# The mask of the attention scores added by TensorE in the accumulation instead of by VectorE, with a new order of steps

## Chip, cores and metric

The kernel runs on one core of a Trainium2 chip. The metric is the device time of one launch in microseconds; lower is better. Nothing is exchanged with other cores.

## The reference, cut to what matters

One transformer layer over 16 sequences of 256 rows of 256 values, in float32: a layer norm, attention with 16 heads of 16 and a mask, a residual, a second layer norm, a gated feed-forward whose three weights are rebuilt from control points, a residual.

```python
scores = jnp.einsum('bihd,bjhd->bhij', q, k) * scale
idx = jnp.arange(s)
mask = idx[None, :] - idx[:, None] > WINDOW // 2      # 16 columns ahead at most
scores = jnp.where(mask[None, None, :, :], -jnp.inf, scores)
attn = jax.nn.softmax(scores, axis=-1)
out = jnp.einsum('bhij,bjhd->bihd', attn, v).reshape(b, s, d)
...
gate_w = spline_reconstruct(gate_cp, INTER, HIDDEN)   # INTER 1024, HIDDEN 256
inter = jax.nn.silu(gate) * up
return jnp.einsum('bsi,hi->bsh', inter, down_w)
```

## The kernel before, in words

Two sequences make a turn; there are 8 turns (`TURNS`). A step is a triple of a kind, a turn and a number, and each engine walks the same list `STEPS` and carries out its own part of each step. The list is not worked out by a scheduler: `steps_of_turn` gives each kind a first time, a gap and a count, `steps_of_start` does the same for the steps that come once, and `all_steps` (L123 to L127) adds turn x `PERIOD` and sorts. Only the order that comes out counts; the times themselves are nowhere waited for. Each engine is strictly in this order, and semaphores carry the dependences.

The kinds, in the course of one turn: `x` loads two sequences; `la`, `lb` are the first layer norm (statistics and normalising on VectorE, a power on GpSimd between them); `zt` transposes on TensorE; `qk` makes queries and keys, as a high part (a copy on ScalarE) and a low part (a subtraction on VectorE); `ld` spreads these by DMA into `QM` and `KS`, so that a head needs 63 or 64 rows of the array and two heads stand one above the other; `s1` makes the scores of two heads, from which only the row maximum is wanted; `mt` transposes the maxima, and a DMA puts them into `QM` as one more row; `sc` makes the scores again, transposed and with the maximum subtracted, for the exponential on ScalarE (`exp`) and two selections on GpSimd that put zeros where the mask is; `v`, `av` make the values and the product with them; `ot`, `on`, `wo` turn, divide and project; `ma`, `mb`, `z2` are the second layer norm; `ga`, `up`, `ic` the gated layer; `dn`, `y` the last product and the store. In each turn there are 16 `s1`, 16 `sc`, 8 `av`, 8 `ga`, 8 `up` and 8 `dn`. The feed-forward of turn t stands in the list among the attention of turn t+1 and t+2.

`s1` (TensorE L638) is four matmuls with 63 rows of the array each: columns 0 to 143 of the pair for the first 128 queries, two heads one above the other, then 256 columns for the second 128 queries. VectorE then adds the mask in place in PSUM (L522: one instruction over 128x512, the four blocks of 128x128 in which an edge of the mask lies, two for each head, with the table `UP` of -1e30 and 0 in bfloat16), waits for its own addition (`masked`), and takes the maximum with two instructions (L529, 288 and 512 elements a row). `sc` (L654) is four matmuls with 64 rows each and the same numbers of columns.

PSUM: four single banks (`ring`) go round among `zt`, `qk`, `v`, `mt`, `av`, `ot`, `on`, `wo`, `z2`, `ga`, `up`, `dn`; two pairs of banks (`pair`) go round among `s1`, `sc` and `ws`. `places` gives each step the place that has been free longest, so that a step of the second group waits until the last but one of that group has been read out (`emptied`: `s1` by the maximum, `sc` by the exponential, `ws` by a sum).

`ws` comes 12 times at the start only: it rebuilds 512 columns of the feed-forward weights with two float32 matmuls (L612) with 32 rows of the array each (shown as four records a chunk). Chunks 0 to 7 alternate between gate and up, in different row groups, and TensorE makes two chunks together, at the odd one of the two; chunks 8 to 11 are made singly. VectorE then multiplies and adds (L485, L487), ScalarE copies, GpSimd subtracts.

All DMAs are issued by SyncE in the order of the list: `ld` three and three of 128 KB, `mt` two, `xr`, `x`, `y`.

The order on TensorE in a steady turn, from the first `s1` of turn 4 (turn in brackets):

```
s1_0(4) sc8(3) ga3 on0 up3 s1_1 sc9 ga4 wo0 s1_2 sc10 up4 ga5 s1_3 sc11 up5 av4 s1_4 ga6 sc12 up6 s1_5 sc13 ga7 av5
s1_6 sc14 up7 s1_7 sc15 av6 mt0 dn0 av7 dn1 ot2 ot3 v0 v1 s1_8 sc0(4) dn2 on1 zt0(5) s1_9 sc1 dn3 zt1 wo1 s1_10 sc2
dn4 qk0 av0 s1_11 sc3 dn5 qk1 s1_12 sc4 dn6 qk2 z20 av1 s1_13 sc5 z21 qk3 dn7 s1_14 sc6 ga0(3) av2 s1_15 sc7 up0 ga1
mt1 up1 av3 ga2 ot0 ot1 up2
```

Of the kernel before, what the change touches and what calls it, by code (L numbers as in the profile page):

```python
# [9 lines left out]
BF16 = mybir.dt.bfloat16  # L10
# [27 lines left out]
DMA = 16  # L38
# [53 lines left out]
PERIOD = 62.31  # L92


def steps(table):

    return [(what, n + by * i, at + gap * i) for what, n, count, by, at, gap in table for i in range(count)]


def steps_of_start():  # L100
    return steps([("raw", 0, 1, 1, -91.31, 0), ("split", 0, 1, 1, -55.65, 0), ("tap", 0, 1, 1, -49.59, 0),
                  ("ws", 0, 4, 2, -41.41, 4.8), ("ws", 1, 4, 2, -41.38, 4.8),
                  ("ws", 8, 4, 1, 24.34, 3.35)])


def steps_of_turn():
    return steps([("x", 0, 1, 1, -84.0, 0), ("la", 0, 2, 1, -69.76, 0.02), ("lb", 0, 2, 1, -64.33, 1.95),
# [13 lines left out]


def all_steps():  # L123

    out = [(at, what, 0, n) for what, n, at in steps_of_start()]
    out += [(t * PERIOD + at, what, t, n) for t in range(TURNS) for what, n, at in steps_of_turn()]
    return [i[1:] for i in sorted(out, key=lambda i: i[0])]  # L127
# [611 lines left out]
```

## Time and profile before

| | us |
|---|---|
| median of three runs | 689.33 |
| lowest and highest | 685.73, 689.99 |
| the profiled execution, its own time | 689.99 |
| its span, first to last instruction | 688.3 |

The profile is of one execution. A time in it counts from the start of the span. Two records of one engine may overlap, since matmuls are pipelined: the duration of a matmul is from its issue to its modelled end, and what a matmul takes away from its engine is read from the distance between the starts. PE is TensorE's matmuls, PEld its loads of weights, DVE is VectorE, ACT is ScalarE, POOL is GpSimd. PEclk is the granted clock as a share of 2.4 GHz, so 0.50 is 1.2 GHz.

### The profile page before, as it was taken

The numbers are of one execution on the slowest core, as the hardware profiler recorded it, in microseconds if no ns is written. First come the engines' busy times: TensorE is split into PE (matmuls) and PEld (weight loads), VectorE is DVE, ScalarE is ACT, GpSimd is POOL, SyncE is SP. The second block draws the span as 40 slices with busy tenths as digits, with TensorE's granted clock in tenths as the row PEclk, the third lists the DMA queues.
The fourth block names the chain that finished last, engine by engine and source line by source line (L and its number), as shares of the span: only waits on it lengthen the run. The fifth ranks groups of instructions, "written<-read, shape, count | busy, mean of one in ns | idle before, by whom it ended". The sixth has DMA issues, their size and how long they took to land.

```text
span 688.3 us, 12013 instructions
## 1 busy us (share of the span) xinstructions
PE 618.8 (90%) x4560; PEld 471.4 (68%) x4560; DVE 482.6 (70%) x956; ACT 265.8 (39%) x448; POOL 202.6 (29%) x244
## 2 busy tenths in 40 slices
PE   1554888799999999999999999999999999999987
PEld 0422633576769776887778777877787769777867
DVE  6557765779787779777878787769868776751440
ACT  1220431335453444344544444344444443453130
POOL 5041221322351134212521244124412341243140
PEclk9955875579999999999999999999999999999999
DMA  8240020211130122112211212121302130100000
GB/s 252 74 145 1 19 75 16 93 49 61 48 113 29 62 78 92 48 62 78 93 48 63 79 50 91 49 83 40 108 31 77 34 108 18 39 10 1 32 0 31
DMA packets 42728, 42.69 MB, mean 62 GB/s; under 512 B 4112, under 2 KB 42096, under 8 KB 42352
## 3 DMA queue, kind: packets, MB, share of 16 engines
q1 hardware_dynamic: 42672, 41.93, 18.6%
q8 instruction: 37, 0.61, 0.4%
q14 instruction: 19, 0.16, 0.1%
HBM read 12.29 MB, written 4.19 MB: 24 GB/s over the span
## 4 chain that ended last, share of the span: by engine, by line
PE 77%; DVE 17%; issue 2%; ACT 2%; DMA 1%; POOL 0%; POOLq 0%; DVEq 0%; ACTq 0%
PE ring L585 12%; PE ring L587 10%; PE ring L586 10%; PE ring L592 8%; PE ring L593 7%; PE ring L594 7%; PE pair L638 6%; DVE M L529 6%; PE ring L662 5%; PE pair L612 4%; DVE pair L522 4%; PE pair L654 3%; PE ring L579 3%; PE ring L669 2%; DVE GU L560 1%
## 5 line engine op out<-in xcount | busy, mean ns | idle before, releaser
L529 DVE TENSOR_REDUCE M<-pair 128x2 f32<-128x288 f32 (+1 forms) x256 | 135.3, 571 | 4.4
L431 ACT ACTIVATE P<-pair 128x800 f32<-128x800 f32 x128 | 107.1, 837 | 72.8 <-PE pair L654 72.1
L387 POOL TENSOR_TENSOR IN<-GU,IN 128x512 fp32r<-128x512 f32 x64 | 82.1, 1284 | 130.3 <-ACT IN L392 130.3
L585 PE MATMUL ring<-YT,WGUh 128*128 128x512 f32 x256 | 111.3, 435 | 0.2 <-DVE YT L469 0.2
L522 DVE TENSOR_TENSOR pair<-pair,UP 128x512 f32<-128x512 f32 x128 | 88.8, 694 | 21.9 <-PE pair L638 21.9
L587 PE MATMUL ring<-YT,WGUl 128*128 128x512 f32 x256 | 101.5, 396 | 0.0
L586 PE MATMUL ring<-YT,WGUh 128*128 128x512 f32 x256 | 101.1, 395 | 0.0
L379 POOL TENSOR_SCALAR_AFFINE_SELECT P<-P 128x448 f32<-128x448 f32 x64 | 37.3, 582 | 215.0 <-ACT P L431 215.0
L638 PE MATMUL pair<-KS,QM 63*128 63x144 f32 (+1 forms) x512 | 68.4, 348 | 19.2 <-DVE M L529 13.7
L592 PE MATMUL ring<-WD,IN 128*128 128x256 f32 x256 | 78.1, 305 | 4.6 <-POOL IN L387 4.6
L560 DVE SCALAR_TENSOR_TENSOR GU<-GU,ring 128x512 f32<-128x512 f32 x64 | 43.9, 687 | 53.7 <-ACT GU L455 53.3
L638 PEld LDWEIGHTS pair<-KS,QM 63*128 63x128 f32 x512 | 41.4, 200 | 58.3 <-DVE M L529 26.5
L593 PE MATMUL ring<-WD,IN 128*128 128x256 f32 x256 | 73.4, 287 | 0.0
L594 PE MATMUL ring<-WD,IN 128*128 128x256 f32 x256 | 73.4, 287 | 0.0
L455 ACT ACTIVATE GU<-ring 128x512 f32<-128x512 f32 x64 | 38.3, 598 | 86.5 <-PE ring L587 86.5
L662 PE MATMUL ring<-P,V 128*32 128x256 f32 (+1 forms) x1024 | 60.3, 356 | 0.0
L585 PEld LDWEIGHTS ring<-YT,WGUh 128*128 128x128 f32 x256 | 48.0, 188 | 15.7 <-issue 2.0
L592 PEld LDWEIGHTS ring<-WD,IN 128*128 128x128 f32 x256 | 49.3, 193 | 10.7 <-issue 7.9
L587 PEld LDWEIGHTS ring<-YT,WGUl 128*128 128x128 f32 x256 | 48.2, 188 | 11.6
L586 PEld LDWEIGHTS ring<-YT,WGUh 128*128 128x128 f32 x256 | 48.5, 189 | 7.2
L654 PE MATMUL pair<-QM,KS 64*128 64x256 f32 (+1 forms) x512 | 48.1, 267 | 2.3 <-DVE W L487 2.3
L593 PEld LDWEIGHTS ring<-WD,IN 128*128 128x128 f32 x256 | 49.7, 194 | 0.2
(79 smaller groups left out, 1026.0 us busy)
## 6 DMA issues: line engine op xcount, KB each, us to landing
KS<-QKS SPq DMA_DIRECT2D x96, 128.0 KB, 2.1
QM<-X SPq DMA_DIRECT2D x48, 128.0 KB, 2.1
QM<-QKS SPq DMA_DIRECT2D x48, 128.0 KB, 2.1
X<-x SPq DMA_DIRECT2D x8, 512.0 KB, 3.9
X<-x SPq DMA_DIRECT2D x16, 256.0 KB, 2.8
out<-X SPq DMA_DIRECT2D x16, 256.0 KB, 2.2
OVER<-over SPq DMA_DIRECT2D x1, 1024.0 KB, 13.1
TAP<-points SPq DMA_DIRECT2D x1, 768.0 KB, 9.0
```

Of the source, the lines that this page charges most:

```text
L387: nc.gpsimd.tensor_tensor(IN[:, n, 1, :], GU[:, n % 2, :], IN[:, n, 0, :].bitcast(F32), ALU.subtract).then_inc(in_low, 1)
L431: nc.scalar.activation(P[:, g % 2, 2 * (n % 2):2 * (n % 2) + 2, :], pair(what, t, n)[:, :, 0:SW], ACT.Exp, scale=SCALE).then_inc(exp_done, 1)
L522: tt(edge, edge, UP[:].rearrange("p (i j) -> p i j", i=2).unsqueeze(1).broadcast_to([128, 2, 2, 128]), ALU.add).then_inc(masked, 1)
L529: i = nc.vector.tensor_reduce(out=M[:, s, it, :].rearrange("p (a k) -> p a k", a=2)[:, :, p], in_=pair(what, t, n)[:, :, cols], axis=AX.X, ...
L585: mm(b[:], wh[:, kb], act[:, 0, kb, :], start=kb == 0, stop=False)
L586: mm(b[:], wh[:, kb], act[:, 1, kb, :], start=False, stop=False)
L587: i = mm(b[:], wl[:, kb], act[:, 0, kb, :], start=False, stop=kb == KB - 1)
L592: mm(b, act(k, 0), w[:, k, 0:D], start=first and k == 0, stop=False, skip_group_check=True)
L593: mm(b, act(k, 0), w[:, k, D:2 * D], start=False, stop=False, skip_group_check=True)
L594: i = mm(b, act(k, 1), w[:, k, 0:D], start=False, stop=False, skip_group_check=True)
L638: i = mm(pr[:, a, c:c + w], QM[r, s, p, it * 128:(it + 1) * 128], KS[r, s, p, 0:w], start=it == 0, stop=it == 1, skip_group_check=True)
L662: i = mm(bk[32 * hl:32 * hl + 32, S - w:S], V[:, n // NG * 2 + jt, n % NG * 4 + hl, :, :].rearrange("p a c -> p (a c)"), P[:, n % 2, hl, c ...
```

## The change

The addition on VectorE goes. `s1` on TensorE gets two more matmuls, one for each head of the pair, with an identity in bfloat16 (`IDB`, a new input of 32 KB) as weights and `UP` as the moving operand, 256 columns each in two pieces, accumulated onto the scores; they use all 128 rows of the array. TensorE and not VectorE now waits for the table, once. The tables of times are others, and so the order of the list is another. `ws` is no longer made two chunks at a time: chunks 0 to 3 are gate, 4 to 7 up, 8 to 11 down, each is made singly, and their places in the list are spread up to the middle of turn 0.

```diff
-PERIOD = 62.31
+PERIOD = 62.0
...
-                  ("ws", 0, 4, 2, -41.41, 4.8), ("ws", 1, 4, 2, -41.38, 4.8),
-                  ("ws", 8, 4, 1, 24.34, 3.35)])
...
-    return steps([("x", 0, 1, 1, -84.0, 0), ("la", 0, 2, 1, -69.76, 0.02), ("lb", 0, 2, 1, -64.33, 1.95),
...
-                  ("s1", 0, 8, 1, -30.71, 3.03), ("mt", 0, 2, 1, -7.48, 32.64),
-                  ("v", 0, 2, 1, -0.83, 1.0), ("s1", 8, 8, 1, 0.91, 2.95),
-                  ("sc", 0, 8, 1, 0.93, 2.95), ("av", 0, 4, 1, 9.46, 5.66),
...
-                  ("sc", 8, 8, 1, 31.62, 3.03), ("on", 0, 2, 1, 31.89, 33.26),
...
+    table = [("x", 0, 1, -70.2, 0), ("la", 0, 2, -62.2, 3.4), ("lb", 0, 2, -57.5, 2.25),
+             ("zt", 0, 2, -53.5, 0.19), ("qk", 0, 4, -45.4, 3.0), ("ld", 0, 2, -40.2, 3.16),
+             ("s1", 0, 8, -25.9, 2.48), ("ld", 2, 2, -8.5, 6.19), ("mt", 0, 2, -7.3, 30.57),
+             ("v", 0, 2, -3.4, 2.97), ("sc", 0, 8, -0.4, 3.31), ("s1", 8, 8, 5.8, 2.39),
+             ("av", 0, 4, 7.4, 7.44), ("sc", 8, 8, 30.0, 3.93), ("ot", 0, 2, 32.4, 0.59),
+             ("xr", 0, 2, 37.9, 11.59), ("on", 0, 2, 38.0, 31.28), ("av", 4, 4, 39.2, 7.25),
+             ("wo", 0, 2, 41.3, 30.92), ("ma", 0, 2, 41.8, 32.5), ("mb", 0, 2, 44.1, 31.5),
+             ("ot", 2, 2, 67.2, 0.21), ("z2", 0, 2, 75.6, 3.69), ("ga", 0, 8, 82.2, 3.68),
+             ("up", 0, 8, 84.8, 3.83), ("ic", 0, 8, 87.6, 3.47), ("dn", 0, 8, 121.5, 2.9),
+             ("y", 0, 2, 133.2, 8.72)]
...
+    out += [(-70, "raw", 0, 0), (-51, "split", 0, 0), (-47, "tap", 0, 0)]
+    out += [((-33, -30.5, -28)[u] if u < 3 else -27 + 6.5 * (u - 2), "ws", 0, u) for u in range(CHUNKS)]
...
-                    sp.dma_start(UP[:], upper).then_inc(mask_loaded, DMA)
+                    for dst, src in ((IDB, identb), (UP, upper)):
+                        sp.dma_start(dst[:], src).then_inc(mask_loaded, DMA)
...
                     dve.wait_ge(s1_made, nth("s1", t, n))
-                    edge = pair(what, t, n)[:, :, AHEAD:AHEAD + 384].rearrange("p a (i j) -> p a i j", j=128)[:, :, 0:3:2, :]
-                    tt(edge, edge, UP[:].rearrange("p (i j) -> p i j", i=2).unsqueeze(1).broadcast_to([128, 2, 2, 128]),
-                       ALU.add).then_inc(masked, 1)
-                    dve.wait_ge(masked, nth("s1", t, n))
...
-                elif what == "ws" and (n % 2 or n >= 8):
+                elif what == "ws":
                     pe.wait_ge(tapped, 1)
-                    us = (n - 1, n) if n < 8 else (n,)
...
+                    m, j = divmod(n, 4)
                     for part in range(2):
...
+                        i = mm(pair(what, t, n)[:, part, :], ROWS[32 * m:32 * m + 32, part, :],
+                               TAP[32 * m:32 * m + 32, j * 512:(j + 1) * 512], start=True, stop=True)
+                    i.then_inc(ws_made, 1)
...
+                    if n == 0 and t == 0:
+                        pe.wait_ge(mask_loaded, 2 * DMA)
                     pr = pair(what, t, n)
                     for it, c, w in ((0, 0, W0), (1, W0, S)):
                         for a in range(2):
                             r = slice(STACK * a, STACK * a + STACK - 1)
-                            i = mm(pr[:, a, c:c + w], QM[r, s, p, it * 128:(it + 1) * 128], KS[r, s, p, 0:w],
-                                   start=it == 0, stop=it == 1, skip_group_check=True)
+                            mm(pr[:, a, c:c + w], QM[r, s, p, it * 128:(it + 1) * 128], KS[r, s, p, 0:w],
+                               start=it == 0, stop=False, skip_group_check=True)
+                    for a in range(2):
+                        i = mm(pr[:, a, AHEAD:AHEAD + 384].rearrange("p (i j) -> p i j", j=128)[:, 0:3:2, :],
+                               IDB[:], UP[:].rearrange("p (i j) -> p i j", i=2), start=False, stop=True,
+                               skip_group_check=True)
                     i.then_inc(s1_made, 1)
```

The order on TensorE in a steady turn of the changed kernel, from the same step:

```
s1_0(4) sc10(3) on0 up4 s1_1 ga5 av4 s1_2 wo0 sc11 up5 ga6 s1_3 sc12 up6 ga7 s1_4 av5 s1_5 up7 sc13 s1_6 s1_7 sc14
av6 mt0 sc15 v0 dn0 av7 v1 sc0(4) dn1 sc1 dn2 ot2 ot3 s1_8 dn3 sc2 on1 av0 s1_9 zt0(5) zt1 dn4 sc3 wo1 s1_10 dn5 sc4
s1_11 z20 av1 dn6 s1_12 sc5 qk0 z21 s1_13 dn7 sc6 qk1 s1_14 ga0(3) av2 s1_15 qk2 sc7 up0 mt1 ga1 qk3 up1 ga2 av3 sc8
up2 ga3 ot0 ot1 sc9 up3 ga4
```

## Rows read from the trace of the kernel before

**Rows 1.** The page, part 1: busy time, share of the span, instructions.

```profile
PE 618.8 (90%) x4560; PEld 471.4 (68%) x4560; DVE 482.6 (70%) x956; ACT 265.8 (39%) x448; POOL 202.6 (29%) x244
```

**Rows 2.** Windows from one stretch of the order to the next; first line: columns.

```profile
core 0: us, PE busy (x) PEld busy (x) DVE busy (x) ACT busy (x) POOL busy (x), PEclk, DMA share, GB/s
30.75:74.72 43.97, 25.32 (x90) 13.85 (x90) 29.04 (x57) 5.70 (x10) 11.57 (x10) 0.53 0.21 70
74.72:95.78 21.06, 15.40 (x146) 10.54 (x145) 17.67 (x30) 11.79 (x19) 4.27 (x8) 0.99 0.13 44
95.78:148.32 52.54, 44.48 (x220) 25.89 (x220) 30.78 (x65) 12.28 (x20) 12.28 (x16) 0.52 0.20 64
...
220.04:291.74 71.70, 70.55 (x566) 55.51 (x565) 56.45 (x117) 31.83 (x54) 22.37 (x28) 1.00 0.21 68
```

**Rows 3.** Waits of PE, 148.32 to 578.38 us: total, times, longest.

```profile
PE ring L644 <- DVE M L529: 5.9, 6, 1.0
```

**Rows 4.** Groups by line, shapes apart, whole span: the mask and the maximum.

```profile
L522 DVE TENSOR_TENSOR pair<-pair,UP 128x512 f32<-128x512 f32 x128 | 88.8, 694 | 21.9 <-PE pair L638 21.9
L529 DVE TENSOR_REDUCE M<-pair 128x2 f32<-128x512 f32 x128 | 87.3, 682 | 0.0
...
L529 DVE TENSOR_REDUCE M<-pair 128x2 f32<-128x288 f32 x128 | 58.8, 459 | 4.4
```

**Rows 5.** Timeline of PE: `s1` and `sc` together between full-height matmuls.

```profile
356.69 0.28 PE L594 MATMUL ring<-WV,ZT 128*128 128x256 f32 x1
356.90 0.50 PE L638 MATMUL pair<-KS,QM 63*128 63x144 f32 x4
357.24 0.35 PE L654 MATMUL pair<-QM,KS 64*128 64x256 f32 x4
357.51 0.39 PE L592 MATMUL ring<-WD,IN 128*128 128x256 f32 x1
357.74 0.28 PE L593 MATMUL ring<-WD,IN 128*128 128x256 f32 x1
357.86 0.28 PE L594 MATMUL ring<-WD,IN 128*128 128x256 f32 x1
```

**Rows 6.** Timeline of PE: `sc` alone between full-height matmuls.

```profile
410.07 0.39 PE L586 MATMUL ring<-YT,WGUh 128*128 128x512 f32 x1
410.31 0.40 PE L587 MATMUL ring<-YT,WGUl 128*128 128x512 f32 x1
410.63 0.45 PE L654 MATMUL pair<-QM,KS 64*128 64x256 f32 x4
411.02 0.50 PE L585 MATMUL ring<-YT,WGUh 128*128 128x512 f32 x1
411.36 0.39 PE L586 MATMUL ring<-YT,WGUh 128*128 128x512 f32 x1
```

**Rows 7.** Timeline of PEld around the steps of rows 5.

```profile
356.58 0.19 PEld L594 LDWEIGHTS ring<-WV,ZT 128*128 128x128 f32 x1
356.90 0.30 PEld L638 LDWEIGHTS pair<-KS,QM 63*128 63x128 f32 x4
...
357.51 0.19 PEld L592 LDWEIGHTS ring<-WD,IN 128*128 128x128 f32 x1
```

**Rows 8.** Timeline of PE, 30 to 100 us: weight chunks, `s1`, `v`.

```profile
35.60 3.78 PE L612 MATMUL pair<-TAP,ROWS 32*128 32x512 f32 x8 [2.87 <-DVE W L487]
...
65.60 0.80 PE L638 MATMUL pair<-KS,QM 63*128 63x144 f32 x4 [0.90 <-DVE M L529]
...
69.69 0.41 PE L593 MATMUL ring<-WV,ZT 128*128 128x256 f32 x1
69.90 0.41 PE L594 MATMUL ring<-WV,ZT 128*128 128x256 f32 x1
...
95.78 3.78 PE L612 MATMUL pair<-TAP,ROWS 32*128 32x512 f32 x4 [1.71 <-DVE M L529]
```

**Rows 9.** Waits of PE, 0 to 148.32 us: the largest for a maximum.

```profile
PE pair L638 <- DVE M L529: 12.2, 11, 1.6
```

More of the change, by code:

```diff
@@ L87, in spline_tables @@
             over.astype(np.float32))
-PERIOD = 62.31
[L95 to L101, printed above, removed]
-                  ("ws", 0, 4, 2, -41.41, 4.8), ("ws", 1, 4, 2, -41.38, 4.8),
-                  ("ws", 8, 4, 1, 24.34, 3.35)])
-def steps_of_turn():
-    return steps([("x", 0, 1, 1, -84.0, 0), ("la", 0, 2, 1, -69.76, 0.02), ("lb", 0, 2, 1, -64.33, 1.95),
[13 rows of a table removed]
+PERIOD = 62.0
+def steps_of_turn():
+    table = [("x", 0, 1, -70.2, 0), ("la", 0, 2, -62.2, 3.4), ("lb", 0, 2, -57.5, 2.25),
[9 rows of a table added]
+    return [(what, n + i, at + gap * i) for what, n, count, at, gap in table for i in range(count)]
 def all_steps():
-    out = [(at, what, 0, n) for what, n, at in steps_of_start()]
-    out += [(t * PERIOD + at, what, t, n) for t in range(TURNS) for what, n, at in steps_of_turn()]
+    out = [(t * PERIOD + at, what, t, n) for t in range(TURNS) for what, n, at in steps_of_turn()]
+    out += [(-70, "raw", 0, 0), (-51, "split", 0, 0), (-47, "tap", 0, 0)]
+    out += [((-33, -30.5, -28)[u] if u < 3 else -27 + 6.5 * (u - 2), "ws", 0, u) for u in range(CHUNKS)]
     return [i[1:] for i in sorted(out, key=lambda i: i[0])]
@@ L172, with build @@
 BEFORE = {**RING_BEFORE, **PAIR_BEFORE}
-def build(nc, x, wqk, wv, wo, points, powers, rows, over, ident, upper, out):
+def build(nc, x, wqk, wv, wo, points, powers, rows, over, ident, identb, upper, out):
     ctx = ExitStack()
@@ L184, in build @@
         ID = sb("ID", [128, 128])
+        IDB = sb("IDB", [128, 128], BF16)
         UP = sb("UP", [128, 256], BF16)
@@ L277, in raw @@
             return RAW[:, i * KB * D:(i + n) * KB * D].rearrange("p (k c) -> p k c", k=KB)
-        def chunk(u):
-            return (u % 2, u // 2) if u < 8 else (2, u - 8)
         def spline_part(u, part):
-            m, j = chunk(u)
+            m, j = divmod(u, 4)
             if m < 2:
@@ L288, in spline_over @@
         def spline_over(u):
-            m, j = chunk(u)
+            m, j = divmod(u, 4)
             if m < 2:
@@ L603, in _ @@
                     pe.wait_ge(ident_loaded, DMA)
-                elif what == "ws" and (n % 2 or n >= 8):
+                elif what == "ws":
                     pe.wait_ge(tapped, 1)
-                    us = (n - 1, n) if n < 8 else (n,)
-                    if n < 8 and BEFORE.get((what, t, n - 1)):
-                        pe.wait_ge(*emptied(BEFORE[what, t, n - 1]))
+                    m, j = divmod(n, 4)
                     for part in range(2):
-                        for u in us:
-                            m, j = chunk(u)
-                            i = mm(pair(what, t, u)[:, part, :], ROWS[32 * m:32 * m + 32, part, :],
-                                   TAP[32 * m:32 * m + 32, j * 512:(j + 1) * 512], start=True, stop=True)
-                            if part:
-                                i.then_inc(ws_made, 1)
+                        i = mm(pair(what, t, n)[:, part, :], ROWS[32 * m:32 * m + 32, part, :],
+                               TAP[32 * m:32 * m + 32, j * 512:(j + 1) * 512], start=True, stop=True)
+                    i.then_inc(ws_made, 1)
                 elif what == "zt":
@@ L728 @@
         "ident": np.eye(128, dtype=np.float32),
+        "identb": np.eye(128, dtype=ml_dtypes.bfloat16),
         "upper": np.concatenate([upper, np.zeros((128, AHEAD)), upper[:, :J1]], axis=1).astype(ml_dtypes.bfloat16),
```

4 lines of the change are left out of this document (1 added, 3 removed), and 9 rows, old and new, of the table PERIOD.

## The prediction

> **What bounds the kernel now.** I read the page's busy shares first, then the windows by stretch, then TensorE's waits, and last single steps in the timeline. TensorE is busy for 90% of the span and VectorE for 70% [rows 1]. The shares mix stretches, so the windows decide. From 148.32 us to 578.38 us the kernel repeats itself: six turns in 430.1 us, 71.7 us each. In one of them TensorE is busy for 70.55 of 71.70 us at the full clock, VectorE for 56.45 [rows 2]. So a steady turn is as long as TensorE's own queue. What it waits there is small: over six turns 5.9 us for the last maximum ahead of `mt` [rows 3], about 1 us a turn. The start is different. Between 30.75 and 74.72 us TensorE is busy for 25.3 of 44.0 us at 0.53 of the clock, and up to 148.32 us the clock is low except in one stretch of 21 us [rows 2]; TensorE waits there for VectorE's chain of mask and maximum, 12.2 us in 11 waits [rows 9].
>
> The question is therefore what an `s1` costs TensorE before and after. That VectorE is given back 88.8 us [rows 4] is worth at most what TensorE waits for it.
>
> **Part 1, what goes.** 128 additions of 694 ns leave VectorE [rows 4]. In the steady turns they lie beside TensorE's work; of the wait ahead of `mt`, 5.9 us [rows 3], I give back 4: it is for the chain of mask and maximum, and 0.7 us less of it removes most of 1.0 us in each of six turns. VectorE gets no later anywhere, and what is late next is TensorE itself.
>
> **Part 2, the columns of the mask.** The trace has no bfloat16 matmul of 256 columns. The nearest are those of the other formats with 256 columns and 128 rows: start to start 0.12 us at full clock (357.74 to 357.86) [rows 5] and 0.21 us at half clock (69.69 to 69.90) [rows 8]. Two for each `s1` are 0.24 us at full clock, 0.42 at half. From 148.32 us on there are 104 of the 128 `s1`, so 104 x 0.24 = 25.0 us, all in the queue that sets the end. Ends: at best the two fill time that the array idles anyway when it goes from 63 rows back to 128 (0.2 us, below) and net 0.04; at worst they run at the 0.24 us of a 512-column matmul (410.07 to 410.31) [rows 6], 0.48 a step. I take 0.24, as the nearest row has the same columns and rows.
>
> **Part 3, the visits to the half-height array.** This is the larger term. An ordinary matmul's weights are loaded beside the one before. Around an `s1` they are not: the last load of the old kind starts at 356.58, the next only at 356.90, and on the way back at 357.51, at the very start of its matmul [rows 7]. The timeline gives the price. `s1` with `sc` behind it, from the start of L594 at 356.69 to that of L593 at 357.74, is 1.05 us, of which two ordinary spacings of 0.12 are not theirs: 0.81 us for both [rows 5]. `sc` alone, from 410.31 to 411.36, is 1.05 us, less two ordinary spacings, which I take at 0.23 (the 0.24 there is rounded): 0.59 us [rows 6]. `s1` alone has the same columns, so two separate visits are 1.18 us, and one more visit costs 1.18 - 0.81 = 0.37 us.
>
> How many visits there are comes from the tables, by adding turn x period to each time and sorting. Before, `s1` and `sc` start 0.02 apart in one half of the turn and 0.9 apart in the other with almost equal gaps (2.95 and 2.95, 3.03 and 3.03), so 15 of 16 `s1` have their `sc` right behind them: 17 visits a turn for 32 steps. After, the gaps are 2.48 and 2.39 against 3.31 and 3.93, and the order shows four `s1` with an `sc` behind. Those four do not help either, since the mask's full-height matmuls now stand between the two. Only two places remain at which an `s1` follows an `sc` directly: 30 visits a turn. That is 13 more in each of six turns, 78, and 3 more in the rest up to the end: 81 x 0.37 = 30.0 us. The way back from `s1` is counted once, at the mask instead of at the next step. Bounds: if the bfloat16 weights cost nothing at the way back, each `s1` is 0.2 us cheaper (357.51 to 357.74 is 0.11 over the ordinary spacing, and 356.69 to 356.90 is 0.09 over it); if another change of format costs once more what `sc` pays at its exit, 0.1 us dearer.
>
> By the Trainium skill, "TensorE: Matmul & The Clock Gate", section "Weight-path perf modes — Fast Weight Load (FWL) and DoubleRow", a load of 128 columns that is not float32 takes a faster path, about twice as fast as measured there. The float32r loads here show 0.19 us each [rows 7]; if the exposed load at the mask took half, 128 `s1` would be some 12 us cheaper in all, an estimate from that page and these rows, and the total 746. No row before has such a load.
>
> **Part 4, the new order.** Pairs are handed on strictly in turn, so a step waits for the last but one. In the new order `sc13, s1_6, s1_7, sc14, av6, mt0` stand close: `s1_7` needs the exponential of `sc13`, `sc14` the maximum of `s1_6`, `av6` the selections behind `sc13`, `mt` the maximum of `s1_7`. With 0.87 us for an `s1` (0.59 + 0.24, and some), 0.59 for `sc` and 1.14 us for the two maxima [rows 4], each is short by 0.2 to 0.4 us at worst. I put 0.3 us a turn, 2 us in all. On ScalarE `v0` now stands ahead of `av7` and its copy waits for that product; behind it are only copies with slack. On SyncE `x` stands between two `ld` and ahead of `mt`; its load waits for the one before, which is issued long before `mt`, so nothing is behind. The other reorderings I cost at nothing, since TensorE's queue covers them.
>
> **Part 5, the start.** The first 8 chunks are made in 8 times 3.78 us at half clock instead of 4 times (a single chunk takes as long as two together [rows 8]), which adds 4 x 3.78 = 15.1 us of TensorE; 8 masks add 3.4 and 7 visits some 3.5. Against it stand 18.7 us in which TensorE is idle between 30.75 and 74.72 [rows 2]: two chunks together take both pairs away and let it wait 2.87 us for VectorE's four operations [rows 8], while single chunks alternate. One `s1` behind the other goes every 1.69 us because of the mask and the maximum on VectorE, with 0.90 us of wait [rows 8]; that wait nearly goes. Laid out step by step this comes to +3 us, with two `sc` already made.
>
> Turn 0, from 74.72 to 148.32 us: 16 masks at half clock are 6.7 us; 12 more visits at about 0.5 us (between 0.37 and twice that) are 6; of the waits of rows 9 some 6 go. And the clock. Before, it rises at about 74 us, after the long row of `v` and its 24 full-height matmuls, and stays up for the 21 us in which `qk` follows [rows 2]. In the new order a chunk stands between `v0` and `v1`, and chunks stand among the `qk`; in the stretch from 95.78 us the clock was low although TensorE was busy for 44.5 of 52.5 us, chunks among it [rows 2]. If it stays low there, TensorE's 15.4 busy us grow by up to 15, partly into 5.7 us of idle, so by 10; at an even chance 5. Together 6.7 + 6 - 6 + 5 = 12 us.
>
> The extra DMA of 32 KB is issued ahead of `UP`, long before the first `s1`, at no cost.
>
> **The sum.** Against the profiled execution, 689.99 us with 1.7 us around its span and 0.7 above the median of 689.33: 25.0 (columns) + 30.0 (visits) - 4 (waits given back) + 2 (hand-offs) + 3 (start) + 12 (turn 0) = +68, so 758 us. A steady turn goes from 71.7 to 71.7 + 16 x 0.24 + 13 x 0.37 - 0.7 + 0.3 = 79.9 us.
>
> **Rivals.** (a) Only the columns count. The array would overlap the way to and from half height with what the mask's loads do, so more visits cost nothing. For it: within `s1` the loads of both heads overlap. Against it: rows 7 and the difference of rows 5 and 6. Then the 30 and the visits' 9.5 of the start go: 25 - 4 + 2 + 5.5 = +28.5, about 719 us.
>
> (b) The new order opens waits. The place is the hand-off of the pairs in the middle of the turn and `ga`'s loop through ScalarE, VectorE and GpSimd; with 1.5 to 3 us a turn of waiting more than I put, and the clock low all through turn 0, it is 18 for the six turns, 5 for the clock and as much again for turn 0, +30 on top: 788 us. For it: the times of the table do not fit a TensorE that takes 80 us for a period of 62. Against: every engine but TensorE has over 15 us of slack in a turn.
>
> (c) Faster. The chain from `s1` over mask and maximum to the next holder of the pair is what TensorE really follows, and 0.7 us less of it in each of 128 steps lets everything close up. What can come back are the waits, 5.9 us steady, 12.2 at the start and the idle between the chunks [rows 3, 9, 2]. It decides only if an `s1` costs TensorE less than some 30/128 = 0.23 us more, so if the mask hides wholly in the turn of the array. Then the 30 come back and the start's 12 of masks and clock stay: 690 - 30 + 12 = 672 us. Against: TensorE is busy in 98% of a steady turn.
>
> **Chances.** My forecast 0.74, (a) 0.13, (b) 0.10, (c) 0.03. The range runs from 718, where (a) lies and where each `s1` is 0.2 us cheaper at its way back (758 - 26) together with a visit at half its price (another 16), to 788, which takes the clock low in turn 0 (+5), 0.1 us more an `s1` (+13) and 2 us a turn of waits (+12). About 1% is what a measurement can tell here: faster 0.03, within 1% 0.02, slower 0.95.
>
> **What the new profile should show.** A steady turn of 79 to 81 us, with TensorE still busy 98% of it and VectorE down to about 45 us a turn; L522 gone; 256 mask matmuls, starting 0.12 us apart in each `s1`, the first after a gap. `sc` behind `s1` no longer 0.34 us after it. The waits ahead of `mt` shorter. The granted clock low for most of 33 to 150 us. I am wrong if a steady turn is below 76 us (the visits or the mask are cheaper than I read) or above 83 (the order waits), or if the first steady turn starts before 150 us or after 180.

## The result and the profile after

| | before | changed |
|---|---|---|
| median, us | 687.72 (4 runs) | 719.28 (4 runs) |
| lowest and highest | 685.73, 689.99 | 716.72, 721.96 |
| profiled execution, its own time | 689.99 | 714.97 |
| its span | 688.3 | 713.2 |

The change makes the kernel slower: the ratio is 1.0458, with a 95% interval of 1.04 to 1.0516. The forecast was 758 us, a loss of 68; the loss is 31.6 us by the medians and 24.9 us by the two spans that the profile lets one compare, since the profiled execution is the shortest of the changed kernel and the longest of the kernel before. One run of x13 below, 725.70 us, was in a slower state and is left out of that kernel's median. The direction held, the time lies just inside the range, and the size is less than half of what was forecast.

The page of the changed kernel, part 1; it answers to [rows 1].

```profile
PE 672.5 (94%) x4816; PEld 493.4 (69%) x4816; DVE 411.2 (58%) x828; ACT 263.6 (37%) x448; POOL 201.8 (28%) x244
```

256 more matmuls, 128 fewer instructions on VectorE. The windows from one `s1_8` (the first of the second eight `s1`) to the next say where the time went; the numbers behind the span are busy us of PE, PEld, DVE, ACT and POOL, then PEclk. They answer to [rows 2].

```profile
30.14:69.66 39.52, 37.62 (x116) 16.91 (x115) 23.13 (x45) 7.66 (x14) 11.18 (x11) 0.64 0.23 81
69.66:133.60 63.94, 56.96 (x399) 33.85 (x398) 39.41 (x79) 22.83 (x40) 16.05 (x22) 0.82 0.20 65
133.60:205.52 71.92, 70.52 (x539) 51.55 (x538) 45.80 (x99) 32.25 (x55) 23.74 (x31) 1.00 0.18 62
205.52:283.53 78.01, 77.61 (x599) 58.85 (x598) 47.35 (x101) 31.73 (x54) 22.27 (x29) 1.00 0.19 62
...
595.56:713.20 117.64, 108.61 (x759) 88.91 (x758) 51.27 (x97) 35.95 (x61) 30.75 (x33) 0.97 0.06 19
```

With the same boundaries before (`s1_8` at 74.72, 148.32, 213.50 and then every 71.7 us up to 572.0, read from TensorE's timeline), the difference of 24.9 us splits into four parts:

| stretch | before, us | changed, us | difference | forecast |
|---|---|---|---|---|
| up to `s1_8` of turn 1 | 148.3 | 133.6 | -14.7 | +15 |
| turn 1 to 2 | 65.2 | 71.9 | +6.7 | +8.2 |
| five turns up to turn 7 | 5 x 71.7 | 5 x 78.0 | +31.6 | +41 |
| from there to the end | 116.3 | 117.6 | +1.3 | +3 |

The last two columns show the step that failed: the start. It was forecast to grow by 15 us and shrank by 14.7, and that alone is 30 of the 43 us. The prediction's own sign of being wrong, a first steady turn before 150 us, is there. The 14.7 are flattered by the choice of executions: the 6.7 us between 31.6 and 24.9 are spread from run to run, and if all of it lies in the start, two median runs differ there by some 8 us. The steady turns do not vary so: in either kernel's profile the five agree to 0.04 us. One reading of mine also has to be mended: I took 578.38 us for `s1_8` of turn 7, but it is `s1_10`. The six turns before are one of 65.2 us and five of 71.7 us, not six of 71.7.

The start, TensorE's timeline of the changed kernel from 36 us; it answers to [rows 8]. A bracket is the idle time ahead and its releaser; L616 is `s1`, L619 the mask, L636 `sc`.

```profile
36.56 0.80 PE L616 MATMUL pair<-KS,QM 63*128 63x144 f32 x4
37.29 0.61 PE L619 MATMUL pair<-UP,IDB 128*128 128x256 bf16 x2
38.13 0.80 PE L616 MATMUL pair<-KS,QM 63*128 63x144 f32 x4 [0.23 <-DVE W L474]
...
39.40 0.80 PE L616 MATMUL pair<-KS,QM 63*128 63x144 f32 x4
```

One `s1` follows another after 1.27 us without a wait (38.13 to 39.40), where it was 1.69 us with 0.90 us of waiting, at the same 1.2 GHz (a granted clock of 0.50). TensorE is busy for 37.6 of 39.5 us here. From 0 us up to `s1_8` of turn 1 it is busy 95.7 of 148.3 us before and 105.3 of 133.6 us after: 9.6 us more busy, and 24.3 us less idle. Its waits for a maximum went from 19.5 us to 2.7 there (12.2 ahead of `s1`, 4.4 ahead of chunks and 2.9 ahead of `mt` before), and those for VectorE's sums of the chunks from 12.0 to 2.9. Of the kernel before, beside [rows 9], and of the changed one:

```profile
PE pair L612 <- DVE M L529: 4.4, 2, 2.7
PE ring L644 <- DVE M L529: 2.9, 2, 2.7
```

```profile
PE pair L616 <- DVE M L510: 2.3, 2, 1.8
PE ring L626 <- DVE M L510: 0.4, 1, 0.4
```

The steady part, TensorE's timeline of the changed kernel: an `s1` with its mask alone, then one with `sc` behind it:

```profile
408.18 0.40 PE L568 MATMUL ring<-YT,WGUl 128*128 128x512 f32 x1
408.50 0.50 PE L616 MATMUL pair<-KS,QM 63*128 63x144 f32 x4
408.93 0.39 PE L619 MATMUL pair<-UP,IDB 128*128 128x256 bf16 x2
409.08 0.47 PE L566 MATMUL ring<-YT,WGUh 128*128 128x512 f32 x1
409.39 0.40 PE L567 MATMUL ring<-YT,WGUh 128*128 128x512 f32 x1
...
416.71 0.40 PE L568 MATMUL ring<-YT,WGUl 128*128 128x512 f32 x1
417.04 0.50 PE L616 MATMUL pair<-KS,QM 63*128 63x144 f32 x4
417.47 0.39 PE L619 MATMUL pair<-UP,IDB 128*128 128x256 bf16 x2
417.80 0.45 PE L636 MATMUL pair<-QM,KS 64*128 64x256 f32 x4
418.18 0.50 PE L566 MATMUL ring<-YT,WGUh 128*128 128x512 f32 x1
418.51 0.39 PE L567 MATMUL ring<-YT,WGUh 128*128 128x512 f32 x1
```

Read as in [rows 5, 6], from the matmul ahead to the second behind, less two spacings of 0.23: the three together take 416.71 to 418.51, so 1.34 us, where `s1` and `sc` took 0.81; `s1` and mask alone take 408.18 to 409.39, so 0.75 us. `sc` alone remains at 0.59 (1.34 - 0.75). The mask thus costs 0.16 us a step, not 0.24. The loads beside it are the likely reason. PEld of the changed kernel at the first of these places:

```profile
408.50 0.30 PEld L616 LDWEIGHTS pair<-KS,QM 63*128 63x128 f32 x4 [0.37 <-issue]
408.93 0.11 PEld L619 LDWEIGHTS pair<-UP,IDB 128*128 128x128 bf16 x2
409.05 0.19 PEld L566 LDWEIGHTS ring<-YT,WGUh 128*128 128x128 f32 x1
```

The two bfloat16 loads together take 0.11 us (94 to 98 ns each), against 0.19 us for one of float32r, and the load on the way back to full height is now the short one. The Trainium skill ("TensorE: Matmul & The Clock Gate", "Weight-path perf modes — Fast Weight Load (FWL) and DoubleRow") states that a load of 128 weights in a type that is not FP32 takes a faster path, measured at about twice the speed; the trace agrees for bfloat16, at 96 ns against the 188 of float32r.

### The profile page after: what moved, and what is told of

Its sections match the earlier page's. It is cut to its first block, busy times and chain, and to the rows that moved or that the text cites. A ratio compares the mean times of both kernels' runs of the same rounds, so it can differ in the third digit from the quotient of the medians.

```text
span 713.2 us, 12397 instructions
## 1 busy us (share of the span) xinstructions
PE 672.5 (94%) x4816; PEld 493.4 (69%) x4816; DVE 411.2 (58%) x828; ACT 263.6 (37%) x448; POOL 201.8 (28%) x244
## 4 chain that ended last, share of the span: by engine, by line
PE 89%; DVE 5%; ACT 2%; issue 1%; POOL 1%; DMA 1%; POOLq 0%; ACTq 0%; DVEq 0%
PE ring L566 12%; PE ring L567 10%; PE ring L568 10%; PE ring L644 8%; PE ring L573 8%; PE pair L616 7%; PE ring L574 6%; PE ring L575 6%; PE pair L636 6%; PE pair L619 5%; PE pair L589 4%; PE ring L560 3%; PE ring L651 2%; ACT P L418 2%; DVE X L495 1%
## 5 line engine op out<-in xcount | busy, mean ns | idle before, releaser
L566 PE MATMUL ring<-YT,WGUh 128*128 128x512 f32 x256 | 107.9, 421 | 0.1
L567 PE MATMUL ring<-YT,WGUh 128*128 128x512 f32 x256 | 101.5, 396 | 0.0
L616 PE MATMUL pair<-KS,QM 63*128 63x144 f32 (+1 forms) x512 | 67.4, 344 | 7.9 <-DVE M L510 3.2
L616 PEld LDWEIGHTS pair<-KS,QM 63*128 63x128 f32 x512 | 41.3, 200 | 43.2 <-issue 27.1
L636 PE MATMUL pair<-QM,KS 64*128 64x256 f32 (+1 forms) x512 | 58.4, 309 | 1.1 <-ACT P L418 0.9
L636 PEld LDWEIGHTS pair<-QM,KS 64*128 64x128 f32 x512 | 38.8, 189 | 29.0 <-issue 12.6
L546 DVE TENSOR_TENSOR GU<-GU,ring 128x512 f32<-128x512 f32 x64 | 43.8, 685 | 21.8 <-PE ring L568 20.4
L573 PEld LDWEIGHTS ring<-WD,IN 128*128 128x128 f32 x256 | 49.5, 193 | 6.2 <-issue 4.9
```

The costliest lines, as they stand in the source:

```text
L566: mm(b[:], wh[:, kb], act[:, 0, kb, :], start=kb == 0, stop=False)
L567: mm(b[:], wh[:, kb], act[:, 1, kb, :], start=False, stop=False)
L573: mm(b, act(k, 0), w[:, k, 0:D], start=first and k == 0, stop=False, skip_group_check=True)
L616: mm(pr[:, a, c:c + w], QM[r, s, p, it * 128:(it + 1) * 128], KS[r, s, p, 0:w], start=it == 0, stop=False, skip_group_check=True)
L636: i = mm(pr[:, a, c:c + w], KS[r, s, p, jt * 128:(jt + 1) * 128], QM[r, s, p, S - w:S], start=jt == 0, stop=jt == 1, skip_group_check=True)
```

## The experiments

Each kernel ran on one chip beside the kernel before. In the tables, "turn 1" is the start of `s1_8` of turn 1, "turn" the steady time from one `s1_8` to the next, both from the profiled execution; the median and the ratio, which is against the kernel before, are over all runs. At the start one profile can lie several us off its kernel's median, and the text says where that matters.

**Which part of the change does what.** Three parts can be set one by one: the place of the mask, the order of the turn, and the chunks (in twos or singly). Four kernels:

x1, the mask alone, on the kernel before:

```diff
-                    tt(edge, edge, UP[...]..., ALU.add).then_inc(masked, 1)
-                    dve.wait_ge(masked, nth("s1", t, n))
...
+                    for a in range(2):
+                        i = mm(pr[:, a, AHEAD:AHEAD + 384]..., IDB[:], UP[:]..., start=False, stop=True,
+                               skip_group_check=True)
```

> The kernel before with the mask moved to TensorE and nothing else: old order, chunks made in twos. Visits to the half-height array go from 17 to 32 a turn, since the mask's full-height matmuls part every s1 from its sc. Theory A (a steady turn is TensorE's queue; 0.16 to 0.24 us for a mask pair, 0.37 us for a visit): turn of 71.7 us grows by 15 x 0.37 + 16 x (0.16 to 0.24) less 1.0 of waits = 7.1 to 8.4 us, to 79 to 80 us, longer than the 78.0 of the changed kernel. Theory B (the visits cost little, the new order itself makes the turn longer): 71.7 + 16 x 0.2 = 75 us. For the start: if the changed kernel's early first s1_8 of turn 1 (133.6 instead of 148.3 us) comes from the mask leaving VectorE, it is near 138 here; if it comes from the single chunks, it is 146 to 150. Total by A 735 to 745 us.

x2, the changed kernel with exactly these lines the other way:

> The changed kernel with the mask back on VectorE: new order, single chunks. Visits 26 a turn (six places at which s1 and sc touch) against 17 before. Theory A: 71.7 + 9 x 0.37 = 75.0 us a turn, plus up to 2 us of waits because the new order spaces s1 more closely than the mask and the maximum allow. Theory B (visits cost nothing): 71.7 us, plus the same waits. The start: by single chunks alone s1_8 of turn 1 comes at 138 us, if it was the mask's leaving at 146 or later. Total by A 700 to 710 us.

x3, the kernel before with single chunks:

```diff
-                  ("ws", 0, 4, 2, -41.41, 4.8), ("ws", 1, 4, 2, -41.38, 4.8),
-                  ("ws", 8, 4, 1, 24.34, 3.35)])
+                  ("ws", 0, 3, 1, -38.0, 2.5), ("ws", 3, 9, 1, -25.5, 6.5)])
...
+                elif what == "ws":
```

> The kernel before with only the chunks changed: made singly, alternating between the two pairs, and spread from the end of qk to the middle of turn 0; mask on VectorE, old order of the turn. Theory C (the start was won by single chunks, because VectorE works on one chunk while TensorE makes the next): s1_8 of turn 1 at 136 to 142 us instead of 148.3, steady turn unchanged at 71.7 us, total 678 to 684 us. Theory D (it was won by the mask leaving VectorE's chain): within 2 us of 148.3 and a total of 688 to 692 us, or later, since a single chunk costs TensorE as much as two together.

x4, the changed kernel with chunks in twos:

```diff
-    out += [((-33, -30.5, -28)[u] if u < 3 else -27 + 6.5 * (u - 2), "ws", 0, u) for u in range(CHUNKS)]
+    out += [((-33, -30.5, -28, -23)[u // 2] + u % 2 * 0.03 if u < 8 else 23.04 + 3.35 * (u - 8), "ws", 0, u)
+            for u in range(CHUNKS)]
...
+                elif what == "ws" and (n % 2 or n >= 8):
```

> The changed kernel with the chunks made in twos again, at the places they had before relative to s1 and sc of turn 0: mask on TensorE, new order of the turn. Theory C: the start gets longer by 8 to 12 us, s1_8 of turn 1 at 142 to 146 us instead of 133.6, total 723 to 728 us. Theory D: s1_8 of turn 1 stays at 132 to 136 us and the total at 715 to 719. The steady turn stays at 78.0 us by both.

| kernel | mask on | order | chunks | turn 1 | turn | median | ratio, 95% interval |
|---|---|---|---|---|---|---|---|
| before | VectorE | old | twos | 148.3 | 71.7 | | |
| x1 | TensorE | old | twos | 138.9 | 78.9 | 725.59 | 1.0533 (1.0499 to 1.0566) |
| x2 | VectorE | new | single | 149.4 | 79.3 to 80.5 | 739.30 | 1.0717 (1.0669 to 1.0766) |
| x3 | VectorE | old | single | 155.0 | 71.7 | 696.59 | 1.0114 (1.0081 to 1.0147) |
| x4 | TensorE | new | twos | 131.2 | 78.0 | 711.29 | 1.0328 (1.0291 to 1.0365) |
| changed | TensorE | new | single | 133.6 | 78.0 | 719.28 | 1.0458 (1.04 to 1.0516) |

My theory C, that single chunks won the start, fell: they lose time with either place of the mask, 6.7 us (x3 against before) and 2.4 us (changed against x4) by the profiles, 7.1 and 8.0 us by the medians. x4 came 0.8 us earlier than either theory allowed, and its median is 3.7 us below both. What wins the start is the mask's leaving VectorE: 9.4 us with nothing else changed (x1, whose profiled execution is at its median). My total for x1 was too high by 10 to 20 us for the same reason. With the new order and single chunks it is 15.8 us (changed against x2), of which up to 10 may be spread: x2's profiled execution, 745.22 us, is its longest, the changed kernel's its shortest. The new order wins 7.7 us at the start with the mask on TensorE (x4 against x1) and 5.6 with it on VectorE (x2 against x3).

x2 went against my expectation in the steady turn, 79 to 80.5 us and not 75 to 77, and so in the total, 739.30 us and not 700 to 710. The windows of one turn of x2 and of x1, columns as above:

```profile
306.79:386.06 79.27, 75.31 (x565) 57.78 (x565) 56.88 (x117) 31.70 (x54) 22.32 (x29) 0.98 0.18 61
```

```profile
288.05:366.94 78.89, 78.33 (x597) 58.28 (x596) 46.36 (x100) 31.95 (x54) 22.35 (x28) 1.00 0.19 61
```

TensorE of x2 stands still for 4.0 us a turn, and the granted clock is not always full. Over two turns its waits for the maximum are:

```profile
PE pair L618 <- DVE M L514: 3.3, 4, 1.2
PE pair L634 <- DVE M L514: 3.3, 2, 1.7
```

By its order x2 has 25 visits a turn, not the 26 put down before the run: seven times one step of `s1` or `sc` follows another. Eight more visits than before are 3.0 us of the 8; most of the rest is such waits, 3.7 us a turn. So the new order does not fit the long chain of mask and maximum, as the old order fits it with waits only ahead of `mt`. With the mask on TensorE the new order is the better of the two by 0.9 us a turn (78.0 against 78.9).

**The price of a visit.** x5 and x6 give the mask's matmuls 64 rows, so that there is no way back to full height between `s1` and `sc`. x5 is on the changed kernel, x6 on the kernel before:

```diff
-                    for a in range(2):
-                        i = mm(pr[:, a, AHEAD:AHEAD + 384]..., IDB[:], UP[:]..., start=False, stop=True, ...)
+                    for h in range(2):
+                        for a in range(2):
+                            r = slice(STACK * a, STACK * (a + 1))
+                            i = mm(pr[:, a, AHEAD:AHEAD + 384]..., IDB[r, :], UP[r, :]..., start=False, stop=h == 1, ...)
```

> The changed kernel with the mask's matmuls at half height: four of 256 columns and 64 rows each, two at a time side by side, so as much of TensorE's time in columns as two at full height, but no way back to full height before an sc. (The second half of the identity is the first again, so half of the queries get no mask in the maximum; the time is that of a full mask.) Visits fall from 30 to 26 a turn. Theory A (0.37 us a visit): 78.0 - 4 x 0.37 = 76.5 us a turn, or up to 77.5 if the four matmuls cost 0.24 us instead of the 0.16 seen. Theory B (visits free, each matmul costs): 78.0 us or more. Turn 0: if full-height masks are what holds the granted clock up there (0.82 against 0.65), the clock falls back to about 0.7 and s1_8 of turn 1 comes near 138 us instead of 133.6; if not, it stays. Total 708 to 714 us.

> The kernel before (old order, chunks in twos) with the mask on TensorE at half height, as in x5: half of the queries without a mask in the maximum. s1, mask and sc stay in one visit, 17 a turn. Theory A: against x1 (78.9 us a turn, 32 visits) 15 visits of 0.37 us go and the columns stay, 0.16 to 0.24 us a step: 73.3 to 74.6 us. Theory B: 78.9 us as in x1. Total by A 690 to 698 us.

| kernel | visits a turn | turn 1 | turn | median | ratio, 95% interval |
|---|---|---|---|---|---|
| x1 | 32 | 138.9 | 78.9 | 725.59 | 1.0533 (1.0499 to 1.0566) |
| x6 | 17 | 140.2 | 75.0 | 697.55 | 1.0122 (1.0091 to 1.0153) |
| changed | 30 | 133.6 | 78.0 | 719.28 | 1.0458 (1.04 to 1.0516) |
| x5 | 25 | 137.4 | 78.05 | 717.33 | 1.0417 (1.0388 to 1.0445) |

A step in x6, TensorE's timeline:

```profile
407.40 0.39 PE L583 MATMUL ring<-YT,WGUl 128*128 128x512 f32 x1
407.72 0.50 PE L636 MATMUL pair<-KS,QM 63*128 63x144 f32 x4
408.06 0.39 PE L641 MATMUL pair<-UP,IDB 64*128 64x256 bf16 x4
408.21 0.43 PE L658 MATMUL pair<-QM,KS 64*128 64x256 f32 x4
408.57 0.50 PE L581 MATMUL ring<-YT,WGUh 128*128 128x512 f32 x1
408.90 0.40 PE L582 MATMUL ring<-YT,WGUh 128*128 128x512 f32 x1
```

The three steps take 1.50 - 0.46 = 1.04 us in one visit, 0.30 us less than at full height (1.34). The mask itself costs 0.23 us here (1.04 - 0.81), since it is four matmuls, two side by side; at full height 0.16. So one visit saved is worth 0.30 + 0.07 = 0.37 us, the price of the prediction. Whole turns give a little less: x1 less x6 is 3.9 us, with 16 x 0.07 = 1.1 for the dearer masks 5.0 us for 15 visits, 0.33 each. The 0.59 that the prediction took for an `s1` alone was `sc`'s; in x2 it is 0.62 (TensorE's timeline, 327.97 to 329.05, less two spacings), which would put the mask at 0.13 and a visit at 0.40, so each price is good to some 0.03 us. Put into a turn: x1 should be 15 x 0.37 + 16 x 0.16 = 8.1 us above the 71.7, less about 1 us of waits that go: 78.8, measured 78.9. x6: 16 x 0.23 = 3.7, less as much: 74.4, measured 75.0, which is 0.4 us above my range. The changed kernel: 13 x 0.37 + 16 x 0.16 - 1 = +6.4, measured +6.3. Theory B, that visits are free, is out. x5 came 0.5 us above the top of what I expected. It has 25 visits and not 26, so five fewer should give 1.9 us and dearer masks take 1.1, which leaves 77.3 against 78.05. The timelines show two reasons. An `s1` with its mask and nothing joined to it takes 0.86 us in x5 (below: 411.68 to 413.00, less two spacings) against 0.75, so where no step joins it the half-height mask costs 0.11 us more and not 0.07. And two of the five visits lie in the group `sc13 s1_6 s1_7 sc14`, which with its neighbours takes 3.86 us in both kernels, since TensorE waits in it for an exponential (0.33 us in the changed kernel, 0.42 in x5).

```profile
411.68 0.40 PE L568 MATMUL ring<-YT,WGUl 128*128 128x512 f32 x1
412.00 0.50 PE L616 MATMUL pair<-KS,QM 63*128 63x144 f32 x4
412.34 0.39 PE L621 MATMUL pair<-UP,IDB 64*128 64x256 bf16 x4
412.67 0.50 PE L566 MATMUL ring<-YT,WGUh 128*128 128x512 f32 x1
413.00 0.40 PE L567 MATMUL ring<-YT,WGUh 128*128 128x512 f32 x1
```

**The start: the clock or the chain?** The granted clock between the first two `s1_8` is 0.65 before, 0.75 in x1 and 0.82 in the changed kernel. So either the mask's full-height matmuls hold up the clock (theory E), or a shorter chain on VectorE makes the start denser and the clock follows (theory F). x9 moves the mask of turn 0 alone, x10 has it on both engines in turn 0, x11 on neither (the maxima of turn 0 are then taken without a mask); all on the kernel before.

```diff
+                    if t:                     # x10: always
                         edge = ...
                         tt(edge, edge, UP[...]..., ALU.add).then_inc(masked, 1)
-                        dve.wait_ge(masked, nth("s1", t, n))
+                        dve.wait_ge(masked, nth("s1", t, n) - 2 * NP)
...
+                    if t == 0:                # x11: never
+                        for a in range(2):
+                            i = mm(pr[:, a, AHEAD:AHEAD + 384]..., IDB[:], UP[:]..., start=False, stop=True, ...)
```

> The kernel before with the mask on TensorE for the 16 s1 of turn 0 only, and on VectorE from turn 1. If the start is won by the mask's place there (x1: s1_8 of turn 1 at 138.9 instead of 148.3), it comes at 139 to 142 us here, and with the old 65.2 and 71.7 us a turn behind it the total is 681 to 683 us: faster than both kernels by about 1% and 5%. If x1's gain was of the masks of turn 1 that stand in that stretch, it stays at 146 to 148 and 688.

> The kernel before with turn 0 masked twice, on TensorE as in x9 and on VectorE as before; all later turns as before. VectorE's chain is as long as before, TensorE has the mask's full-height matmuls. Theory E (the start is won by a higher granted clock, which the full-height matmuls hold up): granted clock in the stretch from 74.7 to 148.3 us up from 0.65 to 0.75, s1_8 of turn 1 at 142 to 146 us. Theory F (it is won by 0.7 us less of VectorE's chain in each of the 16 steps): the clock may rise, but s1_8 comes later than before, at 150 to 156 us, since every link of the chain gets 0.5 us longer. Total by E 682 to 686, by F 691 to 698 us.

> The kernel before with no mask in the maxima of turn 0 (neither on VectorE nor on TensorE; the selections behind the exponential stay), later turns as before. Theory F (length of VectorE's chain per s1 decides the start): s1_8 of turn 1 at 133 to 138 us, earlier than the 140.1 of x9, with a granted clock at or above its 0.73 in the 70 us before. Theory E (the full-height mask matmuls hold the clock up): the clock falls back to 0.65 and s1_8 is not earlier than in x9. Total by F 674 to 680 us.

x12 and x13 are the same on the changed kernel, mask of turn 0 on both engines and on neither:

> The changed kernel with turn 0 masked on VectorE as well, so that both engines carry it. Theory F: the gain of the new order at the start needs the short chain, so s1_8 of turn 1 goes back from 133.6 to 145 to 150 us and the granted clock from 0.82 to about 0.68. Theory E: the clock stays at 0.8 and s1_8 comes at 137 to 141 us. Steady turns 78.0 us. Total by F 725 to 730, by E 717 to 721.

> The changed kernel with no mask in the maxima of turn 0, on neither engine. Theory F: as short a chain as in the changed kernel and less for TensorE: s1_8 of turn 1 at 126 to 131 us, granted clock at 0.78 or more. Theory E: without the full-height matmuls the clock falls to 0.65 to 0.7 and s1_8 comes at 134 us or later. Steady turns 78.0 us. Total by F 706 to 711 us.

| base | mask of turn 0 on | first `s1_8` | turn 1 | clock between them | median |
|---|---|---|---|---|---|
| before | VectorE | 74.7 | 148.3 | 0.65 | |
| before | both (x10) | 74.6 | 151.1 | 0.67 | 692.95 |
| before | TensorE (x9) | 70.5 | 140.1 | 0.73 | 681.73 |
| before | neither (x11) | 67.9 | 137.4 | 0.68 | 676.42 |
| changed | both (x12) | 76.6 | 142.4 | 0.77 | 723.30 |
| changed | TensorE | 69.7 | 133.6 | 0.82 | 719.28 |
| changed | neither (x13) | 72.4 | 135.3 | 0.78 | 712.65 |

On the old order it is the chain. Taking the mask off VectorE brings `s1_8` of turn 1 forward by 11.0 us whether TensorE has it (151.1 to 140.1) or not (148.3 to 137.4), and giving it to TensorE costs 2.7 to 2.8 us either way. By the medians of all runs the first is 11.2 and 12.6 us, the second 3.9 and 5.3. The two windows of x10 and of x9 from the first `s1_8` to that of turn 1:

```profile
74.64:151.12 76.48, 63.95 (x381) 37.97 (x380) 48.71 (x95) 24.17 (x39) 16.60 (x23) 0.67 0.17 56
```

```profile
70.50:140.10 69.60, 58.44 (x381) 34.77 (x380) 42.66 (x87) 24.17 (x39) 16.55 (x23) 0.73 0.18 62
```

The same 381 matmuls, but with VectorE's masks as well the clock was only 0.67: the masks on TensorE did not by themselves bring it up. x6, whose masks are at half height, has 0.71 and `s1_8` at 140.2 us, where x9 has 140.1. (x11 came as early as theory F said, but at a clock of 0.68 in this stretch, below what it expected; over the whole span its runs show 0.937 to 0.942 and those of x9 0.940 to 0.942.) The chain at its plainest is `s1` behind `s1`, here TensorE's timeline of x1: no wait between them, where [rows 8] has 0.90 us each, and only `mt` waits.

```profile
59.67 0.80 PE L636 MATMUL pair<-KS,QM 63*128 63x144 f32 x4
60.40 0.60 PE L639 MATMUL pair<-UP,IDB 128*128 128x256 bf16 x2
60.94 0.80 PE L636 MATMUL pair<-KS,QM 63*128 63x144 f32 x4
...
64.79 0.58 PE L646 MATMUL ring<-ID,M 128*16 128x128 f32 x2 [1.24 <-DVE M L525]
```

On the new order single profiles do not decide. By the profiles the chain is worth 8.8 us (x12 to changed), and x13, with less work than the changed kernel, comes 1.7 us later and 4 us behind theory F's place. But the profiled execution of the changed kernel is its shortest, and that of x13, at 717.72 us, lies 5 us above its median. The medians go in the same order as on the old order: 723.30 us with both masks, 719.28 with TensorE's alone, 712.65 with neither, so 4.0 us for VectorE's mask and 6.6 for TensorE's, from kernels whose own runs spread over 5 to 7 us. x12 fell 3 to 8 us short of theory F's place, and both its total and its clock of 0.77 stand between the two theories' figures. Of x13 the clock, 0.78, is what theory F expected, the place of `s1_8`, 135.3 us, what theory E did, and the median lies 1.7 us above theory F's range.

The clocks speak against theory E here too. x5 has no full-height mask, and between the first two `s1_8` its clock is 0.81 against 0.82 and its time 63.98 us against 63.94. Its `s1_8` of turn 1 stands at 137.4 us, close to the 138 that I had put to theory E, but it is late by 3.8 us already at the first `s1_8`. Over the whole span the runs without full-height masks in turn 0 show mean clocks of 0.948 to 0.955 (x5) and 0.944, 0.957 and 0.961 (x13), and those of the changed kernel lie among them, in line with their times: 714.97 us at 0.959, 716.72 at 0.955, 718.12 at 0.952, 720.44 at 0.948, 721.96 at 0.942. That the chain is worth less here than on the old order is what the medians say; how much less the spread does not let me tell, nor what decides when the clock rises in a run.

What the new order itself wins at the start is faster running of the same work: with the mask on TensorE and chunks in twos, its clock between the first two `s1_8` is 0.86 against 0.75, and TensorE's busy time there 53.8 us against 62.6 (x4 and x1).

```profile
70.43:131.21 60.78, 53.80 (x397) 32.28 (x397) 37.17 (x77) 23.43 (x40) 16.40 (x23) 0.86 0.23 74
```

```profile
70.17:138.91 68.74, 62.61 (x399) 35.43 (x398) 37.37 (x79) 24.15 (x39) 16.66 (x23) 0.75 0.19 63
```

By the medians the two kernels lie 14.3 us apart, 4.4 of them in the five steady turns. Which step of that order keeps the clock up was not tried.

**A version that beats both.** x9 came out at 681.73 us against 689.04 of the kernel before on the same chip: ratio 0.9901, 95% interval 0.9882 to 0.9920, and 5% below the changed kernel. It takes the start's gain and leaves the steady turns at 71.7 us. x14 tried to add the new order of turn 0 and to let TensorE mask the first 8 `s1` of turn 1 too:

```diff
-    out = [(at, what, 0, n) for what, n, at in steps_of_start()]
-    out += [(t * PERIOD + at, what, t, n) for t in range(TURNS) for what, n, at in steps_of_turn()]
+    out = [(at, what, 0, n) for what, n, at in steps_of_first_turn()]
+    out += [(t * PERIOD + at, what, t, n) for t in range(1, TURNS) for what, n, at in steps_of_turn()]
...
+                    if t == 0 or t == 1 and n < NP:
```

> x9 with the changed kernel's table of times for turn 0 (but the second pair of ld where it stood before), chunks in twos, old table from turn 1, mask on TensorE for turn 0 and the first 8 s1 of turn 1, on VectorE from there. If the 9.4 us of x1 and the 7.7 us of the new order at the start add up as they did in x4 (s1_8 of turn 1 at 131.2 us), it comes at 131 to 136 us and the total is 673 to 679 us, below the 681.7 of x9. If the two tables do not fit where they meet, it waits there and comes at 140 us or later.

It failed: 696.63 us, ratio 1.0121 (1.0093 to 1.0149), `s1_8` of turn 1 at 150.0 us. Where the two tables meet TensorE stands still:

```profile
131.84 0.80 PE L658 MATMUL pair<-KS,QM 63*128 63x144 f32 x4 [6.59 <-DVE M L547]
...
144.50 1.56 PE L687 MATMUL ring<-P,V 128*32 128x256 f32 x16 [4.29 <-POOL P L401]
```

Those two alone are 10.9 us. An order is good only as a whole.

## Why the prediction was right or wrong

**The bound (right for the steady turns).** TensorE was busy 98% of a turn and is 99% busy after; VectorE's freed time was worth about 1 us a turn. The boundary of 578.38 us was misread.

**Part 1, waits given back.** The wait ahead of `mt` is gone: over the steady turns TensorE's waits for a maximum come to 0.8 us. Forecast 4 us, with 2 to be lost again by the new order; the measured difference of the part behind `s1_8` of turn 1, 39.6 us, leaves about 7 us given back net, when columns and visits are put in at their measured prices.

**Part 2, the columns: mis-sized.** 0.16 us a step instead of 0.24, so 104 steps are 16.6 us and not 25.0. I had the likely reason in the text, the short bfloat16 load, and an estimate of 12 us for it over all 128 steps, and left it out of the sum because no row before showed such a load; at the price measured in the steady turns it is 0.08 x 128 = 10 us.

**Part 3, the visits: right.** 0.37 us each by the steps of x6 beside those of the changed kernel, 0.33 by the whole turns of x6 and x1, and 13 more in a turn. 81 of them, 30 us, are the largest term of the loss. A steady turn came to 78.0 us, forecast 79.9, and the difference is the mask's 1.3 us and the waits.

**Part 4, the new order.** TensorE's waits come to 3.0 us over all six turns, 2.2 of them at the places I named (for the exponential of `sc13` and the selections behind it); I had put 2. But that the old order would lose by the move was missed: with the mask on TensorE the new order is shorter by 0.9 us a turn than the old, of which 2 visits fewer are 0.7.

**Part 5, the start: wrong, and the cause of the miss.** Three steps in it failed. "That wait nearly goes" was followed by a sum in which masks, visits and chunks used all of it up; in fact the shorter chain is worth 11.0 us against 2.8 us that TensorE's masks cost there (x9, x10, x11), and the first `s1_8` came 5 us earlier, not 3 later. These prices are of the old order; on the new one the medians give 4.0 and 6.6 us, with as much spread. "Of the waits of rows 9 some 6 go" counted only the waits of `s1` for a maximum: TensorE's idle time up to `s1_8` of turn 1 fell by 24.3 us, since the same chain also delays chunks and `mt` (16.8 us of waits for a maximum went) and since TensorE waits less for the sums of the chunks (9.1 us). With the mask alone moved, in x1, 15.3 us of idle time went. And the clock was put lower than before, with the argument that chunks part the full-height work; it was granted at 0.82 instead of 0.65 in the two profiles. The first `s1_8` to the second is 9.7 us shorter and not 12 longer. What I had right was that single chunks cost: 2.4 us with this order by the profiles, 8.0 by the medians.

**The rivals.** The time of rival (a), 719 us, is the measured one, but its mechanism is refuted: it let the visits go for nothing, and they cost 0.37 us each. It met the number by luck: it left out 30 us of visits, and against its sum the start came out 20 us shorter and the masks of the other turns 8 us cheaper. Rival (b)'s waits showed only with the mask on VectorE (x2). Rival (c)'s mechanism, the chain from mask to maximum, is real at the start and worth 11 us there on the old order; in the steady turns it does not decide. Two figures of the prediction do not come out of their own terms: 758 - 26 - 16 is 716 and not 718, and the 18, 5 and 5 of rival (b) are 28 and not 30. Neither changes the forecast.

## What to carry to other kernels

A kernel can be bound by one engine in its steady turns and by a chain over another at its start, and a move of work between them is then good in one and bad in the other: do it where it is good (x9, 1% faster) and cost each stretch by itself. What a chain costs an engine is all of that engine's idle time in the stretch, not only the waits with the chain's name on them. Here two small full-height matmuls between two half-height groups cost more by parting them (0.37 us) than by their columns (0.16 us), and an order of steps written out by hand fits one length of chain: with the longer one it lost 8 us a turn, visits included (x2).

## What the runs showed of the hardware

- A load of 128x128 bfloat16 weights took 94 to 98 ns, one of float32r 188 ns, which is the likely reason that the masks and the way back to full height cost 0.08 us less than by their columns; no run has the mask with the longer load beside it.
- Four matmuls of 64 rows and 256 columns, two side by side, cost 0.23 us in the stream; two of 128 rows for the same sum 0.16 us.
- With 381 matmuls between the first two `s1_8`, the same in both, the granted clock was 0.67 where TensorE waited for the longer chain and 0.73 where it did not (x10, x9); with the short chain and no masks, 365 matmuls, it was 0.68 (x11). In the changed kernel the mean clock differed from run to run, and with it the time, 714.97 us at 0.959 to 721.96 us at 0.942.
- From `s1_8` of turn 7 to the end the kernels with the new order run the same 759 matmuls. They took 115.3 us at a granted clock of 1.00 (x4), 116.2 at 0.99 (x12), 117.6 at 0.97 (changed) and 118.8 at 0.95 (x13), so the spread is not of the start alone.
